# A four-layer fused kernel: decay table built by another engine, small weight products moved forward, anchor weights in two partition groups

### What is the reference?

```python
# layer 0: long convolution; its kernel is a sum over 64 complex modes
dt  = exp(log_dt);  A = -exp(log_A_real) + 1j * A_imag;  dtA = A * dt[:, None]
P   = dtA[:, :, None] * arange(512)                 # 512 = 16 x 32 offsets
Cs  = Cc * (exp(dtA) - 1) / A
K   = 2 * einsum('hn,hnl->hl', Cs, exp(P)).real      # <- decay = |exp(P)|, factored 32 + 16
x   = x + fp8_linear(conv(x, K) + x * D)
x   = x + nf4_ffn(adapter_linear(x))                 # layer 1: 15-level quantisation of w1, w2, w3
# layer 2, weight-only parts
rk  = aux_keys @ Wr.T;  rq = (h @ Wq.T) @ Wr.T        # <- (rk / sqrt(48)) @ Wr is weight-only
aux_out = w @ aux_values @ Wvd.T @ Wvu.T              # <- aux_values @ Wvd.T is weight-only
# layer 3
delta_slice = einsum('bar,er->bae', (x @ A)[:, anchors], LiMEs)   # <- A @ LiMEs.T is weight-only
weights = normalised(softmax(logits) * mask)          # 1024 anchors x 8 experts
p_mix   = einsum('bte,er->btr', repeat(weights, 2), LiMEs)        # <- "ranks"
```

### What was edited?

The decay table (`dec`, 32 heads x 48 offsets) is no longer an angle product on GpSimd followed by one Exp on ScalarE: ScalarE makes it with 32 Exp instructions of 48 columns, each with the head's decay rate as its per-partition scale, ahead of its sines. GpSimd issues its small loads (now 21) before its arithmetic instead of behind it. The loads of avT, wvd and aT are issued on SyncE's queue at the start, ahead of the convolution's input, and go to other places. The products that `prepare` made stand first in TensorE's program and their copies behind ScalarE's big sine; one of them gets to its tile by a small GpSimd copy later. The anchor weights lie on partitions 0 to 7 and 32 to 39 in one bank, with one copy and two products of 512 columns instead of two copies and four products of 256.

```diff
 @block.sync
+            sp.dma_start(avT, A["avT"]...).then_inc(s["l_prep"], 16)      # before Dskip and xconv
+            sp.dma_start(wvd, A["wvd"]...).then_inc(s["l_prep"], 16)
+            sp.dma_start(aT, A["l3aT"]).then_inc(s["l_prep"], 16)
...
 @block.gpsimd
-            pool.wait_ge(s["d_ang"], 1)
-            nc.gpsimd.tensor_tensor(dec, sm[:, 17, :].unsqueeze(2).to_broadcast([P, S, CMULT]),
-                                    cst[:, C_MUL:C_MUL + CMULT]..., ALU.mult).then_inc(s["g_dec"], 1)
-            (five small products of the mode coefficients)
             for dst, src in ((l2r[:, :, :], A["wr"]...), (rq48[:, :], A["wrq"]), ...):
                 pool.dma_start(dst, src).then_inc(s["l_sml"], 16)
...
-            pool.wait_ge(s["a_ang"], 4)
+            (the five small products of the mode coefficients)
+            pool.wait_ge(s["g_dec"], S)
+            pool.wait_ge(s["a_ang"], 3)
             nc.gpsimd.tensor_tensor(trig[:, :, 0:LC], trig[:, :, 0:LC], dec[:, :, 0:LC], ALU.mult).then_inc(s["g_dec"], 1)
...
+            pool.wait_ge(s["a_w16"], 1)
+            nc.gpsimd.tensor_copy(wz[:, :, E:2 * E], w16[:, :, :]).then_inc(s["g_pad"], 1)
 @block.scalar
+            act.wait_ge(s["d_ang"], 1)
+            for h in range(S):
+                nc.scalar.activation(dec[:, h, :], cst[:, C_NEG:C_NEG + CMULT], ACT.Exp, scale=sm[:, 17, h:h + 1]).then_inc(s["g_dec"], 1)
             act.wait_ge(s["d_ang"], 2)
             (two small sines, then the big one)
-            act.wait_ge(s["g_dec"], 1)
-            nc.scalar.activation(dec, dec, ACT.Exp, scale=-1.0).then_inc(s["a_ang"], 1)
+            act.wait_ge(s["p_prep"], 1)
+            (copies rk, wrn, v1, w16 from bank 7)
+            act.wait_ge(s["p_rke"], 1)
+            nc.scalar.activation(kk[0:BOT, 0:NSLOT], ps[0:BOT, 7, 352:352 + NSLOT], ACT.Copy).then_inc(s["a_kk"], 1)
...
-            for k in range(2):
-                act.wait_ge(s["p_wt"], k + 1)
-                nc.scalar.activation(wT[:, k * 512:(k + 1) * 512], ps[0:E, k, :], ACT.Copy).then_inc(s["a_wt"], 1)
+            act.wait_ge(s["p_wt"], 1)
+            nc.scalar.activation(wT, ps[0:64, 0, :], ACT.Copy).then_inc(s["a_wt"], 1)
 @block.tensor
+            pe.wait_ge(s["l_sml"], NSML)
+            pe.wait_ge(s["l_prep"], 48)
+            (the products of prepare(), into bank 7)
+            pe.wait_ge(s["a_rk"], 2)
+            pe.wait_ge(s["a_v1"], 1)
+            pe.wait_ge(s["a_w16"], 1)
+            mm(ps[0:BOT, 7, 352:352 + NSLOT], wrn, rk, True, True).then_inc(s["p_rke"], 1)
             pe.wait_ge(s["d_pp"], 1)
-            pe.wait_ge(s["g_dec"], 2)
+            pe.wait_ge(s["g_dec"], S + 1)
...
-                    if done_step(p, kind, o) == NP * NPROD - 1:
-                        prepare()
...
-            for k in range(2):
-                for t in range(4):
-                    last = nc.tensor.transpose(ps[0:E, k, t * P:(t + 1) * P], tm3[:, 4 * k + t, :], ident)
-                last.then_inc(s["p_wt"], 1)
-            for tb in range(TB):
-                ranks(tb)
+            for t in range(4):
+                for q in range(2):
+                    last = mm(ps[q * 32:q * 32 + E, 0, t * P:(t + 1) * P], tm3[:, 4 * q + t, :], ident, True, True)
+            last.then_inc(s["p_wt"], 1)
+            for half in range(2):
+                ranks(half)          # mm(ps[:, half, :], lim4[g, :], wT[g, :]), g = partitions 32*half to 32*half+7
 @block.vector
-            dve.wait_ge(s["a_ang"], 4)
+            dve.wait_ge(s["g_dec"], S)
             V.tensor_tensor(pc, pc, dec[:, :, LC:], ALU.mult).then_inc(s["d_pp"], 1)
```

More of the change, by code:

```diff
@@ L71 @@
 C_BND = C_PCOL + 1
-C_COLS = C_BND + len(BOUNDS)
+C_NEG = C_BND + len(BOUNDS)
+C_COLS = C_NEG + CMULT
 def constants():
@@ L83, in constants @@
     c[:, C_PCOL] = np.arange(P)
-    c[:, C_BND:] = -BOUNDS * np.float32(STEEP)
+    c[:, C_BND:C_NEG] = -BOUNDS * np.float32(STEEP)
+    c[:, C_NEG:] = -c[:, C_MUL:C_MUL + CMULT]
     diag = (np.arange(NB)[:, None] == (np.arange(TOK) // S)[None, :]).astype(np.float32)
@@ L192, in build @@
         l2q = tail[:, 1536:1792].rearrange("p (c o) -> p c o", c=DC)
-        wvd = tail[:, 1920:2048].rearrange("p (c o) -> p c o", c=DC)
-        avT = acc[:, 0:512].rearrange("p (c o) -> p c o", c=DC)
+        avT = yf[:, 0:512].rearrange("p (c o) -> p c o", c=DC)
+        wvd = yf[:, 512:640].rearrange("p (c o) -> p c o", c=DC)
+        aT = yf[0:RANK, 640:1152]
         wvu = acc[0:VB, 512:1024]
-        v1 = acc[0:VB, 1024:1024 + NSLOT]
+        v1 = sb("v1", [VB, NSLOT])[:, :]
+        w16 = sb("w16", [P, DC, E])
         bm4 = rawf[:, 2048:2048 + P]
@@ L209, in build @@
         b8 = sb("b8", [P, E])
-        lim = sb("lim", [E, RANK])
+        lim = sb("lim", [64, RANK])
         limT = sb("limT", [RANK, E])
-        lim4 = sb("lim4", [E, DC * RANK])
+        lim4 = sb("lim4", [64, DC * RANK])
         cw = sb("cw", [P, 5])
@@ L300, in build @@
         v2T = vf[:, D:2 * D].rearrange("p (c k) -> p c k", c=DC)
-        rk = vf[0:RDIM, 2 * D:2 * D + NSLOT]
-        wrn = vf[0:RDIM, 2 * D + NSLOT:2 * D + NSLOT + BOT]
+        rk = yf[0:RDIM, 1152:1152 + NSLOT]
+        wrn = yf[0:RDIM, 1152 + NSLOT:1152 + NSLOT + BOT]
         PR = w1f[:, 0:TT * NSLOT].rearrange("p (t k) -> p t k", t=TT)
@@ L307, in build @@
         wz = w1f[:, 4096:4096 + DC * P].rearrange("p (c k) -> p c k", c=DC)
-        aT = tf[0:RANK, 2 * TW:3 * TW]
         va = w1f[:, 5120:5120 + P]
@@ L317, in build @@
         gex = [w3f[(0 if i % 2 else YM):(YM if i % 2 else P), i // 2 * TW:(i // 2 + 1) * TW] for i in range(TB)]
-        wT = w3f[0:E, 2048:3072]
+        wT = w3f[0:64, 2048:2048 + ANCH // 2]
         ysm = w3f[hi64, 3072:3072 + 4 * 40].rearrange("p (a b) -> p a b", a=4)
@@ L468, in _ @@
             halves = [slice(half * MODES, (half + 1) * MODES) for half in range(2)]
+            sp.dma_start(sm[halves[0], 1, :], A["log_A_real"]).then_inc(s["l_s4"], 16)
             sp.dma_start(sm[:, 0, :], A["log_dt"].partition_broadcast(P)).then_inc(s["l_s4"], 16)
@@ L479, in _ @@
             sp.dma_start(wsc[:, :], A["w0scale"].partition_broadcast(P)).then_inc(s["l_w0"], 16)
+            sp.dma_start(avT, A["avT"].rearrange("(c p) o -> p c o", p=P)).then_inc(s["l_prep"], 16)
+            sp.dma_start(wvd, A["wvd"].rearrange("(c p) o -> p c o", p=P)).then_inc(s["l_prep"], 16)
+            sp.dma_start(aT, A["l3aT"]).then_inc(s["l_prep"], 16)
             sp.wait_ge(s["g_dsk"], 1)
@@ L581, in _ @@
             sp.wait_ge(s["m_ready"], 15 * NU)
-            for dst, name in ((l2a, "l2a"), (l2u, "wu1"), (l2q, "wq"), (wvd, "wvd")):
+            for dst, name in ((l2a, "l2a"), (l2u, "wu1"), (l2q, "wq")):
                 sp.dma_start(dst, A[name].rearrange("(c p) o -> p c o", p=P)).then_inc(s["l_late"], 16)
@@ L587, in _ @@
             sp.dma_start(l2w, A["l2w"].rearrange("(c p) o -> p c o", p=P)).then_inc(s["l_late"], 16)
-            sp.dma_start(avT, A["avT"].rearrange("(c p) o -> p c o", p=P)).then_inc(s["l_prep"], 16)
-            sp.dma_start(wvu, A["wvu"]).then_inc(s["l_prep"], 16)
-            sp.dma_start(aT, A["l3aT"]).then_inc(s["l_prep"], 16)
+            sp.dma_start(wvu, A["wvu"]).then_inc(s["l_late"], 16)
             sp.wait_ge(s["p_down"], done_step(1, "1", OH - 1))
@@ L619, in _ @@
             pool.dma_start(idr_i[:, :], A["ids"].partition_broadcast(NB)).then_inc(s["l_ids"], 16)
-            pool.wait_ge(s["l_cst"], 16)
-            pool.wait_ge(s["d_ang"], 1)
-            nc.gpsimd.tensor_tensor(dec, sm[:, 17, :].unsqueeze(2).to_broadcast([P, S, CMULT]),
[L623 to L635, removed]
             for dst, src in ((l2r[:, :, :], A["wr"].rearrange("(c p) o -> p c o", p=P)), (rq48[:, :], A["wrq"]),
@@ L644, in _ @@
                              (b3[:, :], A["b3"]), (b8[:, :], A["b3row"][0:E].partition_broadcast(P)),
-                             (lim[:, :], A["lim"]), (limT[:, :], A["limT"]),
+                             (limT[:, :], A["limT"]),
                              (cw[hi64, :], A["conv_w"].partition_broadcast(NB)),
@@ L648, in _ @@
                 pool.dma_start(dst, src).then_inc(s["l_sml"], 16)
+            for q in range(2):
+                pool.dma_start(lim[q * 32:q * 32 + E, :], A["lim"]).then_inc(s["l_sml"], 16)
             for q in range(4):
@@ L651, in _ @@
                 pool.dma_start(lan_i[q * S:(q + 1) * S, :], src.partition_broadcast(S)).then_inc(s["l_sml"], 16)
-            pool.wait_ge(s["a_ang"], 4)
+            pool.wait_ge(s["l_s5"], 64)
+            pool.wait_ge(s["l_aim"], 32)
+            pool.wait_ge(s["d_ang"], 1)
+            pool.wait_ge(s["g_dsk"], 2)
+            nc.gpsimd.tensor_scalar(sm[MODES:P, 3, :], sm[MODES:P, 3, :], -1.0, None, ALU.mult).then_inc(s["g_c"], 1)
+            pool.wait_ge(s["g_c"], 1)
+            root = sm[:, 7:9, :]
+            nc.gpsimd.tensor_tensor(sm[:, 20:22, :], sm[:, 3:4, :].to_broadcast([P, 2, S]), root, ALU.mult).then_inc(s["g_c"], 1)
```

(77 more changed lines are left out.)

### Where does the old version spend its time?

One profiled execution on the slowest core, in us unless ns is written; L12 is line 12 of the kernel. 1 busy time (PEld: TensorE's weight loads), 2 busy tenths in 40 slices (PEclk: granted clock), 3 DMA queues, 4 the chain that ended last, 5 costly groups with the idle time before them and its releaser, 6 DMA issues.

```text
span 915.8 us, 10410 instructions
## 1 busy us (share of the span) xinstructions
PE 863.3 (94%) x3221; PEld 464.2 (51%) x3222; DVE 616.5 (67%) x924; ACT 406.4 (44%) x501; POOL 158.9 (17%) x175
## 2 busy tenths in 40 slices
PE   0399999999999999999989999999999999999998
PEld 0297448998444444444434444444455555454443
DVE  7789998887888888899987644342353254168444
ACT  2124647886787777876867520000012223250200
POOL 6500008900121211221111110002301011100000
PEclk9999999999999999999999999999999999999999
DMA  6596237660000000110000120022110000002022
GB/s 248 153 310 227 84 115 276 199 216 24 24 23 24 17 1 31 33 31 1 31 1 0 44 63 1 0 91 93 29 47 1 1 0 1 1 0 47 0 92 92
DMA packets 34536, 61.20 MB, mean 67 GB/s; under 512 B 5912, under 2 KB 8296, under 8 KB 33784
## 3 DMA queue, kind: packets, MB, share of 16 engines
q1 hardware_dynamic: 33624, 60.48, 19.8%
q0 software_dynamic: 704, 0.10, 0.1%
q10 hardware_dynamic: 160, 0.02, 0.0%
HBM read 51.07 MB, written 8.47 MB: 65 GB/s over the span
## 4 chain that ended last, share of the span: by engine, by line
PE 88%; DVE 6%; POOL 2%; issue 1%; ACT 1%; DMA 1%; SPq 0%; ACTq 0%; POOLq 0%; DVEq 0%
PE ps L908 85%; DVE acc L1500 2%; DVE T L1500 1%; PE ps L950 1%; PE ps L1227 1%; DMA T<-kpad 0%; POOL W1T L622 0%; DMA W2T<-in_log_A_real 0%; DVE raw L1478 0%; DVE amax L1471 0%; DVE W2T L1367 0%; DVE Yp L1866 0%; POOL W1T L654 0%; POOL W2T L632 0%; POOL lan_i L651 0%
## 5 line engine op out<-in xcount | busy, mean ns | idle before, releaser
L725 ACT ACTIVATE above<-raw,cst 128x1024 bf16<-128x1024 f32 (+2 forms) x225 | 271.8, 1233 | 127.2 <-DVE acc L1500 45.0
L1500 DVE SCALAR_TENSOR_TENSOR acc<-above,acc 128x1024 f32<-128x1024 bf16 (+2 forms) x112 | 150.4, 1343 | 31.5 <-ACT above L725 27.6
L908 PE MATMUL ps<-Yp,W3T 128*128 (+1 forms) x740 | 159.4, 370 | 3.0 <-DVE Yp L1513 1.6
L908 PE MATMUL ps<-Up,W2T 128*128 128x512 f32 (+1 forms) x404 | 160.6, 593 | 0.0
L908 PE MATMUL ps<-Up,W1T 128*128 128x512 f32 x344 | 157.2, 599 | 2.8 <-DVE Up L1589 2.6
L1500 DVE SCALAR_TENSOR_TENSOR T<-above,T 128x1024 f32<-128x1024 bf16 (+1 forms) x84 | 117.7, 1401 | 22.7 <-ACT above L725 19.6
L908 PEld LDWEIGHTS ps<-Yp,W3T 128*128 128x128 f32 x740 | 102.2, 191 | 54.6 <-issue 52.1
L908 PEld LDWEIGHTS ps<-Up,W2T 128*128 128x128 f32 (+1 forms) x404 | 66.5, 177 | 85.9 <-issue 85.9
L908 PEld LDWEIGHTS ps<-Up,W1T 128*128 128x128 f32 x344 | 64.8, 192 | 83.2 <-issue 76.9
L908 PE MATMUL ps<-X,W3T 128*128 128x512 f32 (+1 forms) x176 | 79.8, 607 | 0.6 <-DVE Yp L1866 0.6
L908 PE MATMUL ps<-W1T,W2T 128*128 128x512 f32 (+1 forms) x144 | 36.0, 436 | 32.8 <-POOL W1T L654 32.8
(11 more groups left out here) (337 smaller groups left out, 899.7 us busy)
## 6 DMA issues: line engine op xcount, KB each, us to landing
W3T<-in_wa SPq DMA_DIRECT2D x8, 1024.0 KB, 5.5
raw<-in_w SPq DMA_DIRECT2D x20, 256.0 KB, 3.0
W3T<-kpad SPq DMA_DIRECT2D x9, 512.0 KB, 6.9
Up<-in_xconv SPq DMA_DIRECT2D x4, 1024.0 KB, 8.2
X<-in_xT SPq DMA_DIRECT2D x4, 1024.0 KB, 8.7
W1T<-in_wa SPq DMA_DIRECT2D x4, 1024.0 KB, 6.4
xkeep<-X SPq DMA_DIRECT2D x4, 1024.0 KB, 4.7
X<-xkeep SPq DMA_DIRECT2D x4, 1024.0 KB, 9.0
```

Source lines behind the costliest of these rows:

```text
L725: nc.scalar.activation(above[0:h, m % 2, 0:w], raw[0:h, u % 2, 0:w], ACT.Relu, scale=STEEP, bias=cst[0:h, C_BND + i:C_BND + i + 1]).then_i ...
L908: return nc.tensor.matmul(o, l, r, start=start, stop=stop, **kw)
L1500: V.scalar_tensor_tensor(out=ac, in0=src, scalar=float(STEPS[i]), in1=ac, op0=ALU.min, op1=ALU.add).then_inc(s["m_used"], 1)
```

### How long did it take before?

| what | before |
|---|---|
| median of 3 runs | 917.63 us |
| profiled execution: time / span | 917.57 us / 915.8 us |
| TensorE busy | 863.3 us (94%) |
| VectorE busy | 616.5 us (67%) |
| ScalarE busy | 406.4 us (44%) |
| GpSimd busy | 158.9 us (17%) |
| chain that ended last: PE / DVE / POOL | 88% / 6% / 2% |
| granted TensorE clock, mean | 0.995 |

### What did the forecast say?

The first 33 us were taken as bound by GpSimd, with VectorE setting the start after the change; 5.4 (start) + 1.5 (before layer 2) + 0.3 (near the end) = 7.2 us saved, giving 910.4 us, range 907 to 914.5.

### Did it help?

Run time stayed within half a per cent, down by 0.32%.

The changed kernel takes 914.31 us (median of 10 runs, 911.58 to 916.94), the kernel before 917.71 us (median of 10, 914.72 to 919.40). The ratio is 0.9968, 95% interval 0.9954 to 0.9982: faster by 0.32%, a gain of 3.4 us where 7.2 were forecast. The time lies just inside the upper end of the stated range (914.5), and the outcome is the one within 0.5%, to which the forecast gave a chance of 0.19.

A forecast was written before the change was run, and what follows sets the result against it.

The forecast's parts named there:

- 5.4 us at the start: Start of the convolution kernel: TensorE's first product moves from 32.78 to 27.4 us, and the gain reaches the end.
- 1.5 us before layer 2: Between layers 1 and 2: weight products leave TensorE's path, VectorE adding into X sets the start; 1.5 us saved.
- 0.3 us near the end: Anchor-weight products near the end: two products of 512 columns and one copy change the 1.99 us by 0.3 at most.
- should end near 19.5 us, as before: GpSimd's coefficients at the start: loads fill its idle time before 10 us, and the 3.81 us of decay angles are gone.
- A second step: GpSimd's multiplication of the decay into the sines ends near 24 us, so VectorE sets TensorE's start instead.
- the forecast 27.4 us: TensorE's first product, set by VectorE: 28.3 us if nothing else changes, perhaps 1.5 us earlier; 27.4 us taken.
- VectorE's own gain: VectorE's tables at the start: perhaps 1.5 us earlier, as GpSimd's long product no longer runs beside its big operations.
- ScalarE's 32 Exps: Decay table at the start: up to 0.21 us each, about 7 us, ending near 15 us before the big sine's input.
- The strongest way to the other side: Start: late small loads or late convolution input leave the start no earlier, may cost 4 us, ending near 920 us.
- The first half: Of the strongest way to the other side: small loads land late, and TensorE waits for them before the convolution kernel.

### Why was the prediction only half right?

It forecast 910.4 us, 7.2 us less than before; 914.31 us were measured, 3.4 us less. The forecast had three terms: 5.4 us at the start, 1.5 us before layer 2, 0.3 us near the end. The direction was right. The path at the start was right in part: VectorE's tables release TensorE's first product, as forecast, but VectorE had itself been waiting for GpSimd.

**The main cause of the measured gain** is that the convolution kernel's first product comes earlier, by 2.1 us in the profile (32.78 to 30.68 us), because GpSimd's decay angles and loads no longer stand ahead of its last multiplication. The 2.1 us are one profile's figure: in another profile with the same program up to there, GpSimd's wait was longer and the product came at 33.28 us.

**The main cause of the miss** is that the start was sized at 5.4 us. The forecast let the loads fill GpSimd's idle time and counted that idle time as free, so that the five coefficient products, which VectorE needs, "should end near 19.5 us, as before". This step failed: they began at 22.84 us and ended at 24.39. GpSimd's first arithmetic waits about 7.5 us or more behind an instruction that changes its configuration. (The program has one more such change, at 798.7 us, inside a long wait of GpSimd for VectorE.) Before, that wait could lie where GpSimd had nothing to do (2.9 to 10.4 us), and the row that the forecast was read from puts this time down to VectorE. With the loads first it lies behind them (14.9 to 22.8 us), on the path. With a tiny product put ahead of the loads, the wait of 7.53 us moved to that product, from 1.2 to 8.7 us, and the one behind the loads was gone. The Trainium skill, page GPSIMD Engine Reference, section Instruction dispatch, says that the first call to freshly loaded code pays about 6 us with no instruction to be seen behind the change of configuration. The traces agree in where the wait stands and that nothing is to be seen in it; it lasts 7.5 to 10.6 us here, and no run shows that code is loaded in it.

**A second step failed behind it**: the forecast had GpSimd's multiplication of the decay end "near 24 us" and cost VectorE nothing. It ended at 26.7 us and ran beside VectorE's small products, one of which took 2.26 us instead of 0.2. Without that multiplication the same five products took 1.19 us instead of 3.23, and the first product came 5.81 us behind the coefficients' start instead of 7.84. With the coefficients moved to VectorE and the multiplication left out, the first product came at 27.67 us, with VectorE's chain about 0.6 us late in that profile: the forecast 27.4 us was right for VectorE alone, within 0.3 us. With the coefficients moved and the multiplication kept, it came at 29.29 us. The Trainium skill, page SBUF — State Buffer, section Who interferes with whom, says that a VectorE instruction with two SBUF inputs contends with a GpSimd instruction that reads SBUF, and that the order of issue decides which of the two blocks. The trace agrees: GpSimd's instruction of 2.32 us began at 24.35 us, VectorE's at 24.50, and VectorE's took 2.26.

**VectorE's own gain came, and larger than forecast.** Without GpSimd's long product beside them, two of its large operations took 1.19 us instead of 3.59, 2.4 us against the forecast 1.5. No run took that product away alone. The gain was spent waiting for the coefficients (2.73 us).

**ScalarE's 32 Exps** took 7.32 us, near the 7 that were estimated, and ended at 17.25 us, not 15. Behind them came a table load and two small sines, and the big sine began at 18.82 us as before, although its input was ready at 16.5. It cost nothing, because GpSimd and VectorE came later still.

**Before layer 2** the 1.5 us came as forecast: the logits began 6.75 us ahead of before, against 5.20 us at the last common point of the chain in layer 1. But the forecast put the price of TensorE's waiting there at nothing, and 2.74 us were lost to it. TensorE, freed of the weight products, stood idle for 1.51 us, and its granted clock then read 0.50 (the 1.2 GHz level) for nearly 6 us: 40 instructions took 7.43 us instead of 4.69. In that profile the change lost 1.2 us net at this place (2.74 lost, 1.55 gained). With six small products filling the idle time, the clock stayed at 1.00 and the 40 took 4.69 us. Over all runs, a mean granted clock of 0.998, which in the one profile that has it means a single fall of the clock, came in 6 of 12 with the idle time filled and in 4 of 28 with it left.

**Near the end**, where 0.3 us had been forecast, nothing was gained: the products of the anchor weights took 1.13 us instead of 1.99, but VectorE's next instruction began 1.23 us behind their start, against 1.25 before.

**The strongest way to the other side** was that loads land too late for the weight products that now stand first in TensorE's program, or that the convolution's input comes late. It did not happen: the last load released TensorE at 20.63 us, the weight products ended by 26.6, ahead of VectorE, and the convolution's first product was still released by its strips (38.21 us). The first half did happen when the loads were put behind the 7.5 us of GpSimd's wait: the weight products began at 30.28 us, the convolution kernel at 36.16, and that kernel took 919.55 us in its one run.

With both repairs, coefficients on VectorE and the idle time filled, the kernel took 910.86 us, a ratio of 0.9925 (0.9898 to 0.9953) to the kernel before, against 0.9968 for the change as it was made. Single repairs lie between (0.9953 with the idle time filled, 0.9960 with the coefficients moved) and their intervals overlap that of the change, so what each is worth rests on the traces, not on the times.

**What stays open.** The profiled span fell by 4.6 us, more than the median's 3.4. Of it 1.7 us are luck: the kernel before lost its clock behind a 2.63 us wait of TensorE at 468.76 us (48 instructions in 22.56 us), the changed kernel's profile did not behind 2.64 us (20.87 us), and six other profiles of kernels with that wait did. Another 1.56 us came from the first products of the convolution, which ran slowly for a shorter time (256 columns took 0.70 us at first and 0.41 later; the 160 products took 25.80 us instead of 27.36, and 26.0 to 27.2 in the six other profiles). TensorE had done the weight products from 20.6 us on, where before it had been idle to 32.8; but the granted clock reads 1.00 in both, so the records do not show the reason, and no run was made to settle it. What makes GpSimd's wait 7.5 us in one profile and 10.6 in another is open as well.

### What carries over to other kernels?

When work is reordered on an engine, ask what its idle times were hiding: a one-time wait that the profile shows only as unexplained idle time moves with the first instruction that needs it. Moving work off the critical engine makes another engine the one that waits; if TensorE is the one that now stands idle, look for its clock behind that wait: here 1.51 us of idling was mostly followed by several microseconds at 0.50. And an instruction started earlier meets other neighbours: VectorE and GpSimd products that used to follow each other may now collide.

### What did the runs show that was not expected?

- GpSimd's first product or sum waited 7.5 us behind its change of configuration with a tiny product ahead of the loads, and 7.5 to 10.6 us in the five profiles in which such an instruction comes right behind the loads. In the kernel before it was 7.5 us, most of which it would have waited for VectorE anyway. The spread moved the convolution kernel's start by 2.6 us between two profiles of the same program up to there (30.68 and 33.28 us). With the coefficients on VectorE and the multiplication left out, a GpSimd copy of 8 columns stood directly behind the loads and began with no such wait, at 14.85 us; the change of configuration came behind it, at 17.2 us.
- An idle time of 1.51 us before layer 2 was followed by a granted clock of 0.50 in four profiles of five (40 instructions in 6.39, 6.39, 6.39 and 7.43 us; 4.69 in the fifth). In the three profiles without that idle time the 40 always took 4.69 us.
- Two products of 8 rows on different groups of partitions, 512 columns each, took 1.13 us together; the four of 256 columns on one group took 1.99 us. No run separates the width from the groups.
